# One DLRM tower kernel: the last chunk's tiles in another order, with packing spread over queues

## The chip, the cores and the metric

The kernel runs on one NeuronCore of a Trainium2 chip. The metric is the device time of one execution in microseconds (us), the median over runs. The core has TensorE (PE, matmuls), VectorE (DVE), ScalarE (ACT), GpSimd (POOL) and SyncE (SP), each with an instruction stream of its own that it executes in order; DMA transfers are issued from SP, ACT and POOL.

## The reference, cut to what matters

```python
e = stack([tbl_f[ids[:, f]] for f in range(50)], axis=1)      # (2048, 50, 16), f32
gram = einsum('bid,bjd->bij', e, e)
z = gram[:, I, J]                                             # 1225 pairs i < j
h = concatenate([z, dense_ctx], axis=1)                       # (2048, 1241)
h = maximum(h @ W_top1 + b_top1, 0)                           # 512
h = maximum(h @ W_top2 + b_top2, 0)                           # 256
y = h @ W_top3                                                # (2048, 1)
```

For each of 2048 samples, 50 embedding rows of 16 numbers are looked up, all 1225 pairwise dot products formed, and these with 16 dense numbers go through three layers.

## The kernel before

**Tiles.** The 2048 samples are 16 tiles of 128 (`TILE`), in four chunks (`NCH`) of four tiles (`TPC`). Rows of 21 large tables are gathered by GpSimd with one indirect DMA for each table and tile (L363, 336 in all); the 29 small tables are looked up by one-hot matmuls, a chunk ahead (L388, L541). The last chunk (tiles 12 to 15, `c = NCH - 1`) has no lookups beside it any more, and in the program each engine's code for it stands by itself, after its loops.

**A tile's way.** Its stages, with the functions and lines:

- `split_rows` (DVE, L432) splits the gathered rows into a high and a low half in f16, and `turn` (L459, the instruction at L466) transposes them in two instructions.
- `dots` (PE, L549) forms the pair products in four steps e = 0 to 3 of 64 small matmuls into `gram_ps` (four PSUM banks). Each step overwrites the PSUM region of the step before, so it waits for `gram_copied`.
- `copy_dots` (ACT, L653, the instruction at L663) evacuates one step, 114 x 784 elements, into `gram` in SBUF.
- `pack` (SP, L284) moves the products to the layout of the first layer, `z`: nine pieces (`PIECES`) for each of two sides, 18 DMAs (L294), and one DMA for the dense numbers (L295). Pieces 0 to 3 are large (121, 91, 61 and 30 KB), pieces 4 to 8 have 6 KB.
- `split_products`: ACT makes the high f16 half of z (L703, called z_hi here), then DVE the low half (L426, z_lo), and `z_split` is counted up.
- `mlp` (PE, L578): the first layer in five parts g = 0 to 4 (132 matmuls, L574), layer 2 at `L2_STEP` (16 f32 matmuls, L597), layer 3 at `L3_STEP` (4 matmuls, L605). `copy_mlp` (ACT, L706) applies the biases and relu after each (L713 in two parts, L719) and copies and stores y (L726, L728).

**The order in the last chunk.** DVE runs for each t: z_lo of tile t-2, `split_rows(t)`, `turn(t)`; then the z_lo of the last two. PE runs for each tile i: the four dots steps of tile i, with layer 3 of tile i-2 after the first, then the first layer and layer 2 of tile i-1. ACT runs for each i: z_hi of tile i-1, the four evacuations of tile i (with y of i-2 among them), the relus of tile i-1. SP packs tile after tile, both sides; only for the last tile ACT issues side 1 itself (L798 to L800), once its evacuations are done, ahead of the relus of tile 14. So PE multiplies tile i-1 while SP packs tile i.

GpSimd issues gathers without a break and waits only for buffers and for dots three tiles back; `gram`, `turned`, `z` and `z_parts` have two buffers each (t % 2). The tail of PE's order, where i is the tile:

```python
for i in range(TPC):
    for g in range(8):
        dots(c, i, g)
        if g == 1:
            mlp(c, i - 2, L3_STEP)
    for g in range(L3_STEP):
        mlp(c, i - 1, g)
```

## Time and profile before

| | |
|---|---|
| Median of 3 runs | 507.5 us (504.69 to 508.44) |
| The profiled execution | 508.43 us |
| Its span in the profile | 506.6 us |
| PE busy / weight loads | 339.6 us (67%) / 317.0 us (63%) |
| DVE busy | 213.0 us (42%) |
| ACT busy | 163.0 us (32%) |
| POOL busy | 350.9 us (69%) |

The span is the time from the first to the last instruction of the profiled execution, and its microseconds count from its start. Busy shares are averages over stages with different limits. A row of a timeline merges like instructions in a row: its start, how long they took together, engine, line, operation, what is written and read, how many (x), and in brackets how long the engine had been idle before it and what ended that. SPq and ACTq are the instructions with which SP and ACT issue DMAs.

### The profile page before, as it was taken

To read this page: it belongs to the slowest core of one execution; us is meant where nothing else is said; L and a number is where in the kernel's file an instruction comes from. 1 tells how busy PE (TensorE), PEld (TensorE's weight loads), DVE (VectorE), ACT (ScalarE), POOL (GpSimd) and SP (SyncE) were. 2 spreads that over 40 slices of the span, in tenths; PEclk is the share of its full clock that TensorE was granted. 3 is DMA by queue.
4 is the path that set the end of the run, shared out by engine and by line. 5 is a ranking of instruction groups with operands and counts; after the bars stand their busy time and mean duration, and the time that the engine had idled before them with its cause. 6 is when DMAs were issued, how large, how long until landed. Compare 5 with 4: busy or idle time off the path is not lost.

```text
span 506.6 us, 18809 instructions
## 1 busy us (share of the span) xinstructions
PE 339.6 (67%) x8592; PEld 317.0 (63%) x8592; DVE 213.0 (42%) x351; ACT 163.0 (32%) x293; POOL 350.9 (69%) x342
## 2 busy tenths in 40 slices
PE   1676456377787869494877858495875666574767
PEld 1665445276776868493866758385864656474767
DVE  3698996161618172442537181615040221313110
ACT  2347222314342323223550514223431313131321
POOL 5777877777777777777777777777777777770000
PEclk9788678578777988788797979785789585867588
DMA  7965122323332313241232331211212121211200
GB/s 217 410 216 137 49 91 60 80 46 93 62 99 44 111 35 88 35 121 33 48 98 53 94 60 24 56 15 33 39 30 41 34 38 34 37 35 32 53 6 1
DMA packets 63135, 36.55 MB, mean 72 GB/s; under 512 B 52160, under 2 KB 58704, under 8 KB 62928
## 3 DMA queue, kind: packets, MB, share of 16 engines
q1 hardware_dynamic: 50580, 32.06, 21.0%
q0 software_dynamic: 10752, 2.77, 6.3%
q8 instruction: 67, 1.10, 0.9%
q10 hardware_dynamic: 1724, 0.52, 0.4%
q14 instruction: 12, 0.10, 0.1%
HBM read 24.26 MB, written 0.13 MB: 48 GB/s over the span
## 4 chain that ended last, share of the span: by engine, by line
POOL 40%; issue 16%; PE 12%; SPq 10%; DVE 8%; DMA 8%; ACT 5%; ACTq 0%; DVEq 0%; POOLq 0%
POOL emb L363 40%; SPq L294 10%; PE mlp_ps L574 7%; DMA ids_bc<-ids_dram 4%; DVE onehot L388 3%; PE gram_ps L564 3%; ACT gram L663 3%; DMA z_both<-gram 2%; PE mlp_ps L597 1%; DVE turned L466 1%; DVE w_sb L514 1%; DMA emb<-tbl,gidx 1%; DVE z_both L426 1%; PE look_ps L541 1%; ACT z_both L703 1%
## 5 line engine op out<-in xcount | busy, mean ns | idle before, releaser
L363 POOL DMA_INDIRECT emb<-tbl,gidx x336 | 350.4, 1043 | 104.8 <-issue 100.5
L574 PE MATMUL mlp_ps<-z_both,w_sb 127*128 127x128 f16 x2112 | 159.8, 248 | 9.5 <-DVE z_both L426 9.0
L574 PEld LDWEIGHTS mlp_ps<-z_both,w_sb 127*128 127x128 f16 x2112 | 151.0, 114 | 12.9 <-DVE z_both L426 10.5
L564 PE MATMUL gram_ps<-turned 32*64 32x50 f16 x4096 | 56.5, 211 | 105.8 <-ACT gram L663 62.0
L564 PEld LDWEIGHTS gram_ps<-turned 32*64 32x64 f16 x4096 | 45.5, 120 | 117.4 <-ACT gram L663 65.7
L388 DVE TENSOR_SCALAR onehot<-ids_bc,rows 125x2048 f16<-125x2048 f16 (+1 forms) x144 | 93.5, 695 | 44.0 <-PE look_ps L541 36.2
L541 PE MATMUL look_ps<-parts,onehot 125*128 125x64 f16 x1836 | 77.4, 206 | 39.1 <-DVE onehot L388 24.7
L541 PEld LDWEIGHTS look_ps<-parts,onehot 125*128 125x128 f16 x1836 | 71.1, 107 | 43.1 <-issue 19.2
L663 ACT ACTIVATE gram<-gram_ps 114x784 f32<-114x784 f32 x64 | 52.6, 822 | 59.6 <-PE gram_ps L564 59.5
L443 DVE TENSOR_SCALAR split<-emb 128x160 f16<-128x160 f32 (+1 forms) x32 | 6.9, 264 | 134.3 <-DMA emb<-tbl,gidx 134.3
L713 ACT ACTIVATE h<-mlp_ps,b_sb 128x128 f32<-128x128 f32 x64 | 20.0, 364 | 131.1 <-PE mlp_ps L574 123.4
L426 DVE SCALAR_TENSOR_TENSOR z_both<-z_both 127x1408 f16<-127x1408 f32 x16 | 25.9, 1616 | 71.8 <-ACT z_both L703 71.8
L466 DVE STREAM_TRANSPOSE turned<-split 128x800 uint32<-128x800 uint32 x32 | 51.1, 1677 | 0.5
L679 ACT ACTIVATE looked<-look_ps 128x1024 f16<-128x1024 f32 (+1 forms) x28 | 26.8, 956 | 45.4 <-PE look_ps L541 45.4
L597 PE MATMUL mlp_ps<-h,w_sb 128*128 128x128 f32 x256 | 37.5, 306 | 0.0
L597 PEld LDWEIGHTS mlp_ps<-h,w_sb 128*128 128x128 f32 x256 | 34.6, 216 | 0.4
L703 ACT ACTIVATE z_both<-z_both 127x1408 f16<-127x1408 f32 x16 | 22.0, 1374 | 35.2 <-DMA z_both<-gram 18.9
L691 ACT ACTIVATE split<-looked 128x256 f16<-128x256 f16 (+1 forms) x60 | 21.6, 429 | 10.3 <-DVE turned L466 10.3
L719 ACT ACTIVATE h<-mlp_ps,b_sb 128x128 f32<-128x128 f32 x32 | 10.0, 364 | 40.8 <-PE mlp_ps L597 40.8
L605 PE MATMUL mlp_ps<-h,w_sb 128*128 128x128 f32 x64 | 12.4, 321 | 5.8 <-ACT h L719 5.8
L406 DVE COPY_PREDICATED looked<-odd,looked 128x128 uint32<-128x128 int32 (+1 forms) x60 | 14.4, 286 | 1.9 <-ACT looked L679 1.8
L605 PEld LDWEIGHTS mlp_ps<-h,w_sb 128*128 128x128 f32 x64 | 9.2, 206 | 7.9 <-ACT h L719 7.8
(25 smaller groups left out, 71.0 us busy)
## 6 DMA issues: line engine op xcount, KB each, us to landing
ids_bc<-ids_dram SPq DMA_DIRECT2D x28, 512.0 KB
emb<-tbl,gidx POOLq DMA_INDIRECT x336
z_both<-gram SPq DMA_DIRECT2D x31, 121.0 KB
z_both<-w SPq DMA_DIRECT2D x1, 2816.0 KB
z_both<-gram SPq DMA_DIRECT2D x31, 90.8 KB
z_both<-gram SPq DMA_DIRECT2D x155, 6.2 KB
z_both<-gram SPq DMA_DIRECT2D x31, 60.5 KB
gram<-small SPq DMA_DIRECT2D x2, 512.0 KB, 4.9
```

The lines of the kernel that those rows point to most:

```text
L294: sp.dma_start(out, src).then_inc(packed[t % 2], 16)
L363: pool.indirect_dma_start(emb[:, t % TPC, f, :], None, big[f], bass.IndirectOffsetOnAxis(ap=gidx[:, t, f:f + 1], axis=0)).then_inc(gathere ...
L388: nc.vector.tensor_scalar(onehot[0:TP, (SOFF[q] + k) % RING, 0:cnt, :], ids_bc[0:TP, q % IDS_BUFS, 0:cnt, :], rows[0:TP, size, k:k + 1], N ...
L426: nc.vector.scalar_tensor_tensor(z_parts[0:KP, t % 2, 1, :, :], z[0:KP, t % 2, :, :], ZSCALE, z_parts[0:KP, t % 2, 0, :, :], ALU.mult, ALU ...
L466: nc.vector.transpose(out, src[:, :, w0:w0 + WORDS]).then_inc(turned_ready, 1)
L541: last = nc.tensor.matmul(banks[q % len(banks)][:, j % GRP // 2, at:at + width], onehot[0:TP, (SOFF[q] + k) % RING, j % GRP, t * TILE:(t + ...
L564: last = nc.tensor.matmul(gram_ps[STEP * a:STEP * (a + 1), r, i * NF:(i + 1) * NF], turned[p, t % 2, b * NF:b * NF + STEP], buf[p, t % 2, ...
L574: return nc.tensor.matmul(mlp_ps[n // 2][:, n % 2, :], w1_sb[0:KP, k, w, n * 128:(n + 1) * 128], z_parts[0:KP, t % 2, x, k, :], start=(k = ...
L597: last = nc.tensor.matmul(mlp_ps[0][:, o, :], w2_sb[:, n, o * 128:(o + 1) * 128], h1[:, n, :], start=(n == 0 and o == 0), stop=(n == N1 - ...
L663: nc.scalar.activation(out, src, ACT.Copy, scale=1.0 / (SCALE * SCALE)).then_inc(gram_copied, 1)
L679: nc.scalar.activation(out, src, ACT.Copy).then_inc(looked_ready, 1)
L703: nc.scalar.activation(z_parts[0:KP, t % 2, 0, :, :], z[0:KP, t % 2, :, :], ACT.Copy, scale=ZSCALE)\
```

## The change

Only the last chunk is changed. `gram_copied_dve` and `packed_pool` are new semaphores; `evacuation` gives the source and target of an evacuation for some of the four PSUM banks.

- **PE**: after the slot with the dots of tile 11, all of tile 10's layers and the first layer of tile 11. Then for each t: dots steps 0 to 3 of tile t, with layer 2 of t-1 after step 0 and layer 3 of t-1 after step 1, then the first layer of tile t. Each dots step waits for both halves of the evacuation before it.
- **ACT**: for each t: evacuations of banks 0 and 1 (with relu of layer 2 and y of t-1 after the first two), then it issues side 1 of the pack (nine DMAs), z_hi of t, the relus of the first layer of t.
- **DVE**: z_lo of tiles 10 and 11 first; then for each t: `split_rows`, `turn`, evacuations of banks 2 and 3 (`tensor_scalar`), z_lo of t.
- **SP**: side 0 of each pack and the dense numbers.
- **The last tile**: SP and ACT issue pieces 0 to 5 of their side, GpSimd pieces 6 to 8 of both sides, six DMAs, after its gathers. z_hi and z_lo are made in two parts (k 0 to 4, k 5 to 10), and the first layer runs over the first part for all of its outputs, then over the second.

```diff
@@ shared
+LAST_KS = (slice(0, ST // 2), slice(ST // 2, ST))
+        gram_copied_dve = sem("gram_copied_dve")
+        packed_pool = sem("packed_pool")
+        def evacuation(t, e, ks):
+            rows_used = STEP + NF
+            src = gram_ps[0:rows_used, ks, 0:SLOTS * NF].rearrange("p k (b j) -> p j k b", j=NF)[:, 0:NCOL]
+            n = COLS // EVACS
+            out = gram[0:rows_used, t % 2, :].rearrange("p (j b) -> p j b", b=COLS)[:, :, e * n:(e + 1) * n]\
+                .rearrange("p j (k b) -> p j k b", k=Q)[:, :, ks, :]
+            return out, src
@@ sync
-            def pack(c, t, sides=range(TWO)):
+            def pack(c, t, sides=range(TWO), last=False):
...
+                if last:
+                    sp.wait_ge(gram_copied_dve, EVACS * (t + 1))
                 for a in sides:
-                    for piece in PIECES:
+                    for piece in PIECES[:6] if last and t == TPC - 1 else PIECES:
...
-            for i in range(2 * TPC):
-                half_slot(NCH - 1, i, True, False, last=True)
-            pack(NCH - 1, TPC - 1, (0,))
+            pack(NCH - 1, -1)
+            for t in range(TPC):
+                pack(NCH - 1, t, (0,), last=True)
@@ gpsimd, behind all gathers
+            t = TPC - 1
+            pool.wait_ge(z_split, (NCH - 1) * TPC + (t - 1 + Z_CREDIT))
+            pool.wait_ge(gram_copied, EVACS * NTILES + EVAC_CREDIT)
+            pool.wait_ge(gram_copied_dve, EVACS * TPC)
+            for piece in PIECES[6:]:
+                for a in range(TWO):
+                    out, src = piece_of(piece, t, a)
+                    pool.dma_start(out, src).then_inc(packed_pool, 16)
@@ vector
+            def copy_dots(t, e):
+                if e == 0:
+                    dve.wait_ge(packed[t % 2], (NCH - 1) * (TPC // 2 * PIECE_INC) + PIECE_INC * (t // 2 + 1))
+                dve.wait_ge(gram_done, (NCH - 1) * (EVACS * TPC) + (EVACS * t + e + 1 + GRAM_CREDIT))
+                out, src = evacuation(t, e, slice(2, Q))
+                nc.vector.tensor_scalar(out, src, 1.0 / (SCALE * SCALE), None, ALU.mult).then_inc(gram_copied_dve, 1)
...
-            for t in range(TPC):
-                slot(NCH - 1, t, True, False)
-            split_products(NCH - 1, TPC - 2)
-            split_products(NCH - 1, TPC - 1)
+            c = NCH - 1
+            split_products(c, -2)
+            split_products(c, -1)
+            for t in range(TPC):
+                split_rows(c, t)
+                turn(c, t)
+                for e in range(EVACS):
+                    copy_dots(t, e)
+                if t < TPC - 1:
+                    split_products(c, t)
+            for part, ks in enumerate(LAST_KS):
+                split_products(c, TPC - 1, part, ks)
@@ tensor
+                if last and EVACS * t + e > 0:
+                    pe.wait_ge(gram_copied_dve, EVACS * t + e)
...
-            for g in range(L3_STEP):
+            for g in (*range(FEED), L2_STEP, L3_STEP):
                 mlp(c, -2, g)
-            for i in range(TPC):
-                for g in range(8):
-                    dots(c, i, g)
-                    if g == 1:
-                        mlp(c, i - 2, L3_STEP)
-                for g in range(L3_STEP):
-                    mlp(c, i - 1, g)
-            mlp(c, t - 1, L3_STEP)
-
-            for g in (*range(FEED), L2_STEP, L3_STEP):
+            for g in range(FEED):
+                mlp(c, -1, g)
+            for t in range(TPC):
+                for e in range(EVACS):
+                    dots(c, t, e, last=True)
+                    if e < 2:
+                        mlp(c, t - 1, (L2_STEP, L3_STEP)[e])
+                if t < TPC - 1:
+                    for g in range(FEED):
+                        mlp(c, t, g)
+
+            for part, ks in enumerate(LAST_KS):
+                pe.wait_ge(z_split, NTILES + part + Z_CREDIT)
+                for n in range(N1):
...
+                    for k in range(ks.start, ks.stop):
+                        for w, x in ((0, 0), (0, 1), (1, 0)):
+                            last = nc.tensor.matmul(mlp_ps[n // 2][:, n % 2, :], ...)
+                    if part == 1 and n % 2 == 1:
+                        last.then_inc(mlp_done, 1)
+            for g in (L2_STEP, L3_STEP):
                 mlp(c, t, g)
@@ scalar
+            def pack(t):
+                act.wait_ge(z_split, (NCH - 1) * TPC + (t - 1 + Z_CREDIT))
+                act.wait_ge(gram_copied, (NCH - 1) * (EVACS * TPC) + (EVACS * t + EVACS + EVAC_CREDIT))
+                act.wait_ge(gram_copied_dve, EVACS * (t + 1))
+                for piece in PIECES[:6] if t == TPC - 1 else PIECES:
+                    out, src = piece_of(piece, t, 1)
+                    act.dma_start(out, src).then_inc(packed[t % 2], 16)
...
+            for g in range(8):
                 copy_mlp(c, -2, g)
-            for i in range(TPC):
-                split_products(c, i - 1)
...
+            split_products(c, -1)
+            for g in range(FEED):
+                copy_mlp(c, -1, g)
+            for t in range(TPC):
+                for e in range(EVACS):
+                    copy_dots(c, t, e, slice(0, 2))
+                    if e < 2:
+                        copy_mlp(c, t - 1, (L2_STEP, L3_STEP)[e])
+                pack(t)
+                for ks in LAST_KS if t == TPC - 1 else (slice(0, ST),):
+                    split_products(c, t, ks)
+                for g in range(FEED):
+                    copy_mlp(c, t, g)
+            for g in (L2_STEP, L3_STEP):
+                copy_mlp(c, TPC - 1, g)
```

## Rows read from the trace of the kernel before

**Rows 1.** The page, busy tenths of GpSimd in 40 slices of the span.

```profile
POOL 5777877777777777777777777777777777770000
```

**Rows 2.** The chain of waits from 345 to 507 us, its shares by line.

```profile
by line: SPq L294 32.8%; PE mlp_ps L574 17.9%; issue 10.2%; ACT gram L663 9.0%; PE gram_ps L564 8.7%; DMA z_both<-gram 5.1%; PE mlp_ps L597 4.3%; DVE z_both L426 1.9%; ACT z_both L703 1.7%; DMA emb<-tbl,gidx 1.4%; DVE turned L466 1.0%; PE m
```

**Rows 3.** SP's timeline, 360 to 507 us: start, us, what.

```profile
375.85 14.74 SPq L294 DMA_DIRECT2D z_both<-gram  x18
...
390.64 0.68 SPq L295 DMA_DIRECT2D z_both<-dense  x1
...
400.56 14.74 SPq L294 DMA_DIRECT2D z_both<-gram  x18
...
475.31 7.38 SPq L294 DMA_DIRECT2D z_both<-gram  x9
```

**Rows 4.** ACT's timeline, 340 to 507 us.

```profile
392.79 1.38 ACT L703 ACTIVATE z_both<-z_both 127x1408 f16<-127x1408 f32 x1 [7.00 <-DMA z_both<-gram]
...
395.78 0.82 ACT L663 ACTIVATE gram<-gram_ps 114x784 f32<-114x784 f32 x1 [0.76 <-PE gram_ps L564]
...
475.38 7.59 ACTq L800 DMA_DIRECT2D z_both<-gram  x9
```

**Rows 5.** DVE's timeline, 340 to 507 us.

```profile
377.90 3.31 DVE L466 STREAM_TRANSPOSE turned<-split 128x800 uint32<-128x800 uint32 x2
...
394.19 1.63 DVE L426 SCALAR_TENSOR_TENSOR z_both<-z_both 127x1408 f16<-127x1408 f32 x1 [12.99 <-ACT z_both L703]
...
459.11 0.42 DVE L443 TENSOR_SCALAR split<-emb 128x160 f16<-128x160 f32 x2 [13.66 <-DMA emb<-tbl,gidx]
```

**Rows 6.** PE's timeline, 360 to 507 us.

```profile
375.71 7.54 PE L574 MATMUL mlp_ps<-z_both,w_sb 127*128 127x128 f16 x132
...
396.65 0.81 PE L564 MATMUL gram_ps<-turned 32*64 32x50 f16 x64 [0.92 <-ACT gram L663]
...
399.39 9.93 PE L574 MATMUL mlp_ps<-z_both,w_sb 127*128 127x128 f16 x132
...
409.16 2.04 PE L597 MATMUL mlp_ps<-h,w_sb 128*128 128x128 f32 x16
...
412.34 0.71 PE L605 MATMUL mlp_ps<-h,w_sb 128*128 128x128 f32 x4
...
449.02 9.05 PE L574 MATMUL mlp_ps<-z_both,w_sb 127*128 127x128 f16 x132
...
491.41 9.99 PE L574 MATMUL mlp_ps<-z_both,w_sb 127*128 127x128 f16 x132 [3.79 <-DVE z_both L426]
```

**Rows 7.** Stretches: us, busy time and count by engine, granted clock, DMA share, GB/s.

```profile
375.70:379.00 3.30, 3.30 (x61) 3.29 (x60) 2.81 (x7) 0.39 (x2) 2.39 (x4) 1.00 0.34 70
...
491.40:494.00 2.60, 2.59 (x25) 2.59 (x26) 0.00 (x0) 0.00 (x0) 0.00 (x0) 0.50 0.00 0
...
497.00:499.00 2.00, 2.00 (x39) 2.00 (x37) 0.00 (x0) 0.63 (x2) 0.00 (x0) 1.00 0.03 8
```

**Rows 8.** Stretches as above, for the DMA share of one-queue and split packs.

```profile
375.80:390.60 14.80, 10.78 (x217) 10.33 (x215) 5.02 (x8) 2.17 (x8) 11.15 (x13) 1.00 0.28 55
...
478.00:479.00 1.00, 1.00 (x13) 1.00 (x11) 0.00 (x0) 0.00 (x0) 0.00 (x0) 0.50 0.84 190
...
484.00:485.00 1.00, 1.00 (x14) 1.00 (x11) 0.00 (x0) 0.63 (x2) 0.00 (x0) 1.00 0.03 8
```

**Rows 9.** GpSimd's timeline, 340 to 507 us; the second row is its last.

```profile
444.25 2.02 POOL L363 DMA_INDIRECT emb<-tbl,gidx  x1 [0.30 <-issue]
...
455.32 0.95 POOL L363 DMA_INDIRECT emb<-tbl,gidx  x1 [0.30 <-issue]
```

**Rows 10.** Groups of instructions by line and shape: busy us, mean ns, idle before.

```profile
L443 DVE TENSOR_SCALAR split<-emb 128x160 f16<-128x160 f32 x16 | 4.1, 258 | 134.3 <-DMA emb<-tbl,gidx 134.3
...
L663 ACT ACTIVATE gram<-gram_ps 114x784 f32<-114x784 f32 x64 | 52.6, 822 | 59.6 <-PE gram_ps L564 59.5
...
L713 ACT ACTIVATE h<-mlp_ps,b_sb 128x128 f32<-128x128 f32 x64 | 20.0, 364 | 131.1 <-PE mlp_ps L574 123.4 <-issue 7.7
```

More of the change, by code:

```diff
@@ L296, in pack, with half_slot @@
                              dense[:, :, bass.ds(c * CHUNK + t * TILE, TILE)]).then_inc(dense_in[t % 2], 16)
-            def half_slot(c, i, before, load, last=False):
-                if i == 0 and not last:
+            def half_slot(c, i, before, load):
+                if i == 0:
                     load_sample_ids(c + 1)
@@ L421, in compare_and_pick, with split_products @@
                     pick(n, SOFF.index(s - RING) - 1)
[L423 to L427 removed]
+            def split_products(c, t, part=0, ks=slice(0, ST)):
+                dve.wait_ge(z_hi, c * TPC + (t + 1) + part)
+                nc.vector.scalar_tensor_tensor(z_parts[0:KP, t % 2, 1, ks, :], z[0:KP, t % 2, ks, :], ZSCALE,
+                                               z_parts[0:KP, t % 2, 0, ks, :], ALU.mult, ALU.subtract)\
                     .then_inc(z_split, 1)
+            def copy_dots(t, e):
[4 more added lines that the diff above has]
+                nc.vector.tensor_scalar(out, src, 1.0 / (SCALE * SCALE), None, ALU.mult).then_inc(gram_copied_dve, 1)
             STEPS = 3
@@ L466, in turn, with slot @@
                     nc.vector.transpose(out, src[:, :, w0:w0 + WORDS]).then_inc(turned_ready, 1)
-            def slot(c, t, before, more):
+            def slot(c, t, before):
                 mine = range(t * PER_SLOT, (t + 1) * PER_SLOT)
-                if more:
-                    for s in mine[:EARLY]:
-                        compare_and_pick(c + 1, s)
-                if more:
-                    for s in mine[EARLY:]:
-                        compare_and_pick(c + 1, s)
-                else:
-                    split_products(c, t - 2)
+                for s in mine:
+                    compare_and_pick(c + 1, s)
                 split_rows(c, t)
                 turn(c, t)
-                if more and (before or t >= 2):
+                if before or t >= 2:
                     split_products(c, t - 2)
-                if more and t == TPC - 1:
+                if t == TPC - 1:
                     for q in range(NG):
@@ L508, in _ @@
             for t in range(TPC):
-                slot(0, t, False, True)
+                slot(0, t, False)
                 if t == 0:
@@ L610, in slot @@
                 for g in range(8):
-                    if before or t >= 1:
-                        dots(c, t - 1, g)
+                    if g % 2 == 0 and (before or t >= 1):
+                        dots(c, t - 1, g // 2)
                     if before or t >= 3:
@@ L633, in _ @@
                     slot(c, t, True, True)
-            c, t = NCH - 1, TPC - 1
+            c = NCH - 1
             slot(c, 0, True, False)
-            for g in range(L3_STEP):
+            for g in (*range(FEED), L2_STEP, L3_STEP):
                 mlp(c, -2, g)
-            for i in range(TPC):
-                for g in range(8):
-                    dots(c, i, g)
-                    if g == 1:
-                        mlp(c, i - 2, L3_STEP)
-                for g in range(L3_STEP):
-                    mlp(c, i - 1, g)
-            mlp(c, t - 1, L3_STEP)
-            for g in (*range(FEED), L2_STEP, L3_STEP):
+            for g in range(FEED):
[11 more added lines that the diff above has]
+                for n in range(N1):
+                    if part == 0 and n % 2 == 0:
+                        pe.wait_ge(mlp_copied, c * (4 * TPC) + (4 * t + n // 2 - 1 + MLPE_CREDIT))
+                    for k in range(ks.start, ks.stop):
+                        for w, x in ((0, 0), (0, 1), (1, 0)):
+                            last = nc.tensor.matmul(mlp_ps[n // 2][:, n % 2, :],
+                                                    w1_sb[0:KP, k, w, n * 128:(n + 1) * 128],
+                                                    z_parts[0:KP, t % 2, x, k, :],
+                                                    start=(n % 2 == 0 and k == 0 and w + x == 0),
+                                                    stop=(k == ST - 1 and w == 1), skip_group_check=True)
+                    if part == 1 and n % 2 == 1:
+                        last.then_inc(mlp_done, 1)
+            for g in (L2_STEP, L3_STEP):
                 mlp(c, t, g)
@@ L652, in _, with copy_dots @@
         def _(act):
-            def copy_dots(c, t, e):
+            def copy_dots(c, t, e, ks=slice(0, Q)):
                 if e == 0:
```

46 lines of the change are left out of this document (10 added, 36 removed).

## The prediction, made before the changed kernel ran

> **What bounds the kernel now.** I read the page first. GpSimd's gathers fill nearly every slice of the span until the last four, where it stands idle [rows 1]; the last gather is issued at 455.32 and ends at 456.27 [rows 9]. So until then the rate of gathers sets the pace, and behind it comes a drain. The edit touches only the last chunk (tiles 12 to 15), so I then asked for the chain of waits from 345 us on: the queue of SyncE that packs (L294) holds 33% of it, more than anything else, then the first layer on TensorE with 18% [rows 2]. Third came the timelines of SP, ACT, DVE and PE in that stretch. In SP's, the reader is to see a beat: packs of tiles 11 to 15 begin at 375.85, 400.56 and so on to 475.31, four steps of 24.87 us on average [rows 3]. One step is: pack 14.74 + dense 0.68, about 1.5 until they land and ACT's high half z_hi begins (390.64 + 0.68 = 391.32, begun 392.79), z_hi 1.38, then four rounds of pair products and evacuation, some 6.5 [rows 3, 4]. TensorE's first layer of the tile before (9 to 10 us) lies *beside* the pack: it runs from 399.39, the pack from 400.56 [rows 3, 6]. That overlap is what the reader must keep in mind.
>
> The order of before thus is a pipeline two tiles deep: SP packs tile t while TensorE multiplies t-1. The last gathers are read at 459.11 [rows 5]; the span ends 47.5 us later.
>
> **The change, part by part.** The anchor is the end of z_lo of tile 11, 394.19 + 1.63 = 395.82 [rows 5]: what precedes it (SP's 18 packs of tile 11, its landing, ACT's z_hi at 392.79) keeps its order and its queue.
>
> *Order on TensorE.* The last chunk becomes: dots(t) in four steps, with layers 2 and 3 of t-1 in the first two, then first layer of t, which waits for z_split of t. TensorE executes in order, so behind that wait stand the dots of t+1, and behind these the evacuations and packs of t+1. All of a tile's stages now lie one after another. Its period has four terms.
>
> - a) From the end of a first layer to the last evacuation. Four dots at about 0.95 (0.81 when alone [rows 6]), layer 2 at 2.04 and layer 3 at 0.71 [rows 6]. The evacuations are halved between ACT and DVE. An ACT half of 392 elements: by the rows with 784 elements (822 ns) and 128 elements (364 ns) the slope is 0.70 ns, so 0.55 us; DVE has no row that reads PSUM, and I bound it by the line through 160 elements (258 ns) and 1408 elements (1.63 us), 0.51 us, and by the whole ACT copy, 0.82, above [rows 5, 10]. The nearer kind of work is the line, I take 0.55. The first two halves hide behind layers 2 and 3; those of steps 2 and 3 are exposed, step 1 partly behind layer 3. Working along: dots 0.95, layer 2 to 2.9, dots to 3.85, ACT copy to 4.45 and layer 3 to 4.6, dots to 5.5, copy 6.1, dots 7.05, copy: 7.7 us. (Lower end, dots 0.81 throughout: 6.9.)
> - b) The pack. Nine pieces on SP with dense, nine on ACT. The last tile of before shows this split already: SP 7.38, ACT 7.59 [rows 3, 4]. SP's dense adds 0.68 plus waits, and 1.5 to land: z_hi begins 9.75 after the last evacuation, against 17.2 for one queue. Gain in this term 7.4. That the wires allow it: over one-queue packs the DMA engines are 28% busy, 4.1 us of work, and in the split pack they peak at 0.84 around 478.5 and are at 0.03 by 484 [rows 8]. The Trainium skill (DMA: Bandwidth & Descriptors, Issuing engines are not separate DMA queues) says that issuing from several engines saves only the issuing time; by it this term could stay at 17.2 where transfers, not issues, were the limit, which [rows 8] speak against.
> - c) z_hi then z_lo: 392.79 to 395.82 and 0.05 to the first matmul, 3.1 us [rows 4, 5].
> - d) The first layer, 132 matmuls. Before shows 7.54 where the clock stood at 1.00 from the start, and 9.93, 9.05, 9.99 where it began at 0.50 [rows 6, 7]. In the row with 9.99 TensorE had stood idle only 3.8 us before; in the new order it stands idle in b and c, 12.85 us. I take 10.0, lower end 7.54. (The half-clock part runs at 2.60/25 = 104 ns a matmul, the rest at 51 [rows 7].) The Trainium skill (TensorE: Matmul & The Clock Gate, Part 1: The HAM clock gate) has an idle TensorE fall to 1.2 GHz, against this change, which makes the gap; by it each first layer pays 10.0, by the 7.54 row the sum would be 5 x 2.46 = 12.3 us less.
>
> Period: 7.7 + 9.75 + 3.1 + 10.0 = 30.55, against 24.87 now.
>
> *DVE.* split_rows and turn of tile 12 move behind z_lo of tile 11. Before, that turn ran at 377.90 for 3.31 [rows 5]; now it begins after 395.82, and with some 1.8 of splitting ends near 401. It is hidden by the first layer of tile 11 (395.87 to 405.87); without that cover it would cost 5.1. Tiles 13 to 15 turn beside the first layer before theirs, too; tile 15's rows are there at 459.11 and wait. DVE's evacuations may slow a gather's descriptors, but the gathers end at 456.27 and are needed about 486, a slack near 27 us: nothing.
>
> *SP, ACT and GpSimd queues.* ACT issues nine DMAs a tile and stands for 7.59 us in them; behind stand z_hi (which waits for them anyway) and the relus, whose matmuls come later: nothing. GpSimd's six pieces stand behind its gathers, long over.
>
> *Last tile.* Pieces 0 to 5 on SP and ACT: 6 x 0.82 + 0.68 + 1.6 = 7.2 on SP, the lower end. GpSimd's six have no row of their kind; the nearest is a gather at 0.95 with 0.30 between, and 2.84 from its end to the first reader (456.27 to 459.11): 6 x 1.25 - 0.3 + 2.84 = 10.0 [rows 5, 9]. A gather that took 2.02 [rows 9] would make it 14.7. I take 10.0, so the third queue gains nothing over 9.75. In halves, z_hi and z_lo of 640 elements (0.7 and 0.8) free the first layer after 1.6 instead of 3.1. Then 10.0 and, from 501.4 to the span's end at 506.6, 5.2.
>
> *The sum.* First layer of 11: 395.87 + 10.0 = 405.87. Three periods: + 91.65 = 497.52, the first layer of tile 14 ended. Last tile: + 7.7 + 10.0 + 1.6 + 10.0 + 5.2 = 532.0, against 506.6: **25.4 us more**. Seen from the other side: before needs 99.5 us from 375.85 to the last pack at 475.31, the new order needs 129.4 to reach it (505.2); the end after it shrinks from 31.3 to 26.8. The tile that ends last gets quicker, and it starts 30 us later.
>
> The profiled execution took 508.43 us with a span of 506.6; the median of three is 507.5 (504.69 to 508.44). 507.5 + 25.4 = 532.9; I say 532.
>
> **The rivals.**
> 1. *TensorE finds its clock high.* All five first layers at 7.54, 5 x 2.46 = 12.3 less: 520. For it, only the 375.71 row, which came straight behind other matmuls; against it, every layer after a gap [rows 6, 7].
> 2. *The clock never rises in a layer.* 132 x 0.104 = 13.7 each: 532 + 18.5 = 550. Against it: it rose within each layer shown.
> 3. *Evacuation and GpSimd's issues dearer.* DVE's halves at 0.82 or a little more in three exposed rounds of four tiles, 3 us, plus 4.7 for slow issues on GpSimd: 540.
> 4. *Splitting the pack brings nothing*, because the transfers set its length: 7.4 more in three periods and about 7 in the last: 561. By [rows 8] unlikely. It is the case in which the rule of the Trainium skill named under b would decide.
> 5. *Faster: the drain is ruled by the last tile alone.* If the three periods were short enough that tile 15 is turned at 459.1 + 5.1 before TensorE is free, the end would be 464.2 + 7.7 + 10.0 + 1.6 + 10.0 + 5.2 = 498.7, with the offset 500. That needs the last pack at 471.9, so periods of at most (471.9 - 413.6)/3 = 19.4 us; it breaks even with before at 22.1 us. The lower ends of all four terms give 6.9 + 9.6 + 3.0 + 7.54 = 27.0. Something in the order must overlap that I read as serial.
> 6. *Nothing measurable*: the same oversight in part, periods near 22 to 23 us: 507.
>
> **How the numbers follow.** Forecast 0.76, rival 1 0.06, rival 2 0.03, rival 3 0.08, rival 4 0.02, rival 5 0.02, rival 6 0.03. All lower ends together, 395.87 + 7.54 + 3 x 27.0 + 6.9 + 7.2 + 1.6 + 7.54 + 5.2 = 512.9, still lie 6 us above before, more than 1%, about what a measurement of this kernel can tell from no change. So faster has rival 5 alone, 0.02, the same within 1% rival 6, 0.03, slower 0.95. First layers at 9.05 with dots at 0.81 would give 532 - 4.8 - 3.2 = 524; the range reaches below that to rival 1, a little under it, and above to rival 3: 519 to 540. Outside it are rivals 2, 4, 5 and 6, 0.10 in all.
>
> **What would show it.** In the changed kernel's timelines: packs on SP beginning about 30 us apart (413.6, 444, 475, 505), each 7.4 long; ACTq rows of nine beside them; ACT's z_hi 9.7 after each; first layers of 10 us directly after z_lo, with TensorE idle for 13 us before them at clock 0.50; the longest wait that of PE at L574 for z_lo; the last first layer starting 1.6 after z_hi; the gathers' end unmoved near 456. The forecast is wrong if PE rows of dots(t+1) appear inside the pack of t, if the first layer takes 7.5, if z_hi follows the last evacuation by clearly other than 9.7, or if the GpSimd pieces land far later than 10.

## The result, and the profile after

| | before | after |
|---|---|---|
| Median | 506.12 us (504.20 to 508.44, 10 runs) | 528.95 us (527.27 to 530.75, 10 runs) |
| The profiled execution's span | 506.6 us | 529.5 us |
| Ratio | | 1.0448, 95% interval 1.0422 to 1.0475 |

The changed kernel is 4.5% slower, 22.8 us. The forecast was 532 (519 to 540), slower. Both profiled executions (508.43 and 531.27 us) lie 2.3 us above their medians, so the two spans differ by 22.9 us, as the medians do. Lines of the changed kernel have other numbers: the pack is L308 (SP), L761 (ACT) and L399 (GpSimd), the first layer L606 and for the last tile L690, evacuations L708 (ACT) and L459 (DVE), z_hi L751, z_lo L449.

The chain of waits of after, from 345 us to the end, its shares by line:

```profile
by line: PE mlp_ps L606 26.5%; SPq L308 21.7%; PE mlp_ps L629 7.0%; PE gram_ps L596 7.0%; DMA z_both<-dense 5.8%; PE mlp_ps L690 4.9%; DVE z_both L449 4.8%; issue 4.7%; ACT z_both L751 4.1%; DVE gram L459 2.8%; PE mlp_ps L637 1.5%; POOL emb
```

Against [rows 2] the first layer has gone from 17.9% to 26.5% and L690 with 4.9% beside it, the pack from 32.8% down to 21.7%. Before, the chain ran through SP's issuing for the packs of tiles 11 to 14, with the first layers of tiles 11 to 13 hidden beside it; only those of tiles 14 and 15 stood in it whole. Now the packs and the first layers of tiles 12 to 15 all stand in it, one after the other.

SP's timeline of after:

```profile
415.00 7.36 SPq L308 DMA_DIRECT2D z_both<-gram  x9
...
445.54 7.69 SPq L308 DMA_DIRECT2D z_both<-gram  x9
...
475.78 7.36 SPq L308 DMA_DIRECT2D z_both<-gram  x9
...
505.98 5.35 SPq L308 DMA_DIRECT2D z_both<-gram  x6
```

Packs begin 30.54, 30.24 and 30.20 us apart, 7.4 to 7.7 long, where those of [rows 3] were 24.87 apart and 14.7 long. PE's timeline of after (in brackets the idle time before and what ended it):

```profile
397.22 9.96 PE L606 MATMUL mlp_ps<-z_both,w_sb 127*128 127x128 f16 x132 [9.33 <-DVE z_both L449]
...
427.87 9.99 PE L606 MATMUL mlp_ps<-z_both,w_sb 127*128 127x128 f16 x132 [13.90 <-DVE z_both L449]
...
458.53 10.02 PE L606 MATMUL mlp_ps<-z_both,w_sb 127*128 127x128 f16 x132 [13.71 <-DVE z_both L449]
...
488.44 10.40 PE L606 MATMUL mlp_ps<-z_both,w_sb 127*128 127x128 f16 x132 [13.38 <-DVE z_both L449]
...
504.53 0.75 PE L596 MATMUL gram_ps<-turned 32*64 32x50 f16 x64 [1.03 <-DVE gram L459]
...
515.27 9.00 PE L690 MATMUL mlp_ps<-z_both,w_sb 127*128 127x128 f16 x132 [9.99 <-DVE z_both L449]
```

Each first layer stands directly behind z_lo. Those of tiles 12 to 14 have 13.4 to 13.9 us of nothing before them and take 10.0 to 10.4 us; the last has 9.99 and takes 9.00. Before, the layers of tiles 11 to 14 followed without idle time, because dots stood ahead of them and the pack ran beside them. What TensorE's clock does, by three stretches, the first in a gap, the other two in the last first layer (us, busy times, granted clock third from the end, DMA share, GB/s):

```profile
478.00:479.00 1.00, 0.00 (x0) 0.00 (x0) 0.00 (x0) 0.00 (x0) 0.00 (x0) 0.50 0.82 185
...
515.30:518.00 2.70, 2.70 (x26) 2.70 (x27) 0.79 (x1) 0.00 (x0) 0.00 (x0) 0.50 0.00 0
...
520.00:524.00 4.00, 4.00 (x75) 4.00 (x73) 0.00 (x0) 0.63 (x2) 0.00 (x0) 1.00 0.00 0
```

Clock 0.50 (1.2 GHz) in the idle stretch and at the start of the layer, 1.00 (2.4 GHz) at its end: 26 matmuls in 2.70 us, then 75 in 4.00. The Trainium skill (TensorE: Matmul & The Clock Gate, Part 1: The HAM clock gate) has an idle TensorE at 1.2 GHz; the trace agrees.

ACT's and GpSimd's timelines of after, z_hi of tile 12 and 15 and the issues of the last tile:

```profile
415.02 7.93 ACTq L761 DMA_DIRECT2D z_both<-gram  x9
...
424.78 1.38 ACT L751 ACTIVATE z_both<-z_both 127x1408 f16<-127x1408 f32 x1 [9.94 <-DMA z_both<-dense]
...
506.00 5.19 ACTq L761 DMA_DIRECT2D z_both<-gram  x6
...
513.62 1.47 ACT L751 ACTIVATE z_both<-z_both 127x640 f16<-127x640 f32 x2 [7.80 <-DMA z_both<-dense]
```

```profile
456.42 0.94 POOL L377 DMA_INDIRECT emb<-tbl,gidx  x1 [0.30 <-issue]
...
506.68 3.50 POOL L399 DMA_DIRECT2D z_both<-gram  x6 [49.32 <-DVE gram L459]
```

z_hi begins 9.78 after the pack's start for tile 12, 7.64 for tile 15. GpSimd's six pieces are issued in 3.50 us, and its gathers end at 457.36, 1.1 us later than before (456.27 in [rows 9]); its unchanged pack of tile 11 begins 1.3 us later too.

### The profile page after: what moved, and what is told of

Same layout as the page of the kernel before. It is cut to its first block, busy times and chain, and to the rows that moved or that the text cites. A ratio compares the mean times of both kernels' runs of the same rounds, so it can differ in the third digit from the quotient of the medians.

```text
span 529.5 us, 18854 instructions
## 1 busy us (share of the span) xinstructions
PE 332.6 (63%) x8592; PEld 312.6 (59%) x8592; DVE 221.0 (42%) x368; ACT 158.7 (30%) x294; POOL 355.3 (67%) x348
## 4 chain that ended last, share of the span: by engine, by line
POOL 41%; PE 17%; issue 14%; DVE 9%; SPq 8%; DMA 7%; ACT 3%; ACTq 0%; POOLq 0%; DVEq 0%
POOL emb L377 41%; PE mlp_ps L606 9%; SPq L308 8%; DMA ids_bc<-ids_dram 4%; DVE onehot L411 3%; PE mlp_ps L629 2%; PE gram_ps L596 2%; DMA z_both<-dense 2%; PE mlp_ps L690 2%; DVE z_both L449 2%; ACT z_both L751 1%; DVE w_sb L539 1%; DVE gram L459 1%; DVE turned L497 1%; PE look_ps L575 1%
## 5 line engine op out<-in xcount | busy, mean ns | idle before, releaser
L606 PE MATMUL mlp_ps<-z_both,w_sb 127*128 127x128 f16 x1980 | 149.0, 247 | 55.9 <-DVE z_both L449 55.5
L606 PEld LDWEIGHTS mlp_ps<-z_both,w_sb 127*128 127x128 f16 x1980 | 141.1, 114 | 59.2 <-DVE z_both L449 57.2
L596 PE MATMUL gram_ps<-turned 32*64 32x50 f16 x4096 | 52.3, 203 | 79.6 <-DVE turned L497 46.7
L596 PEld LDWEIGHTS gram_ps<-turned 32*64 32x64 f16 x4096 | 42.7, 112 | 89.1 <-DVE turned L497 45.1
L708 ACT ACTIVATE gram<-gram_ps 114x784 f32<-114x784 f32 (+1 forms) x64 | 47.4, 741 | 64.0 <-PE gram_ps L596 63.8
L449 DVE SCALAR_TENSOR_TENSOR z_both<-z_both 127x1408 f16<-127x1408 f32 (+2 forms) x17 | 25.9, 1531 | 79.2 <-ACT z_both L751 79.2
L751 ACT ACTIVATE z_both<-z_both 127x1408 f16<-127x1408 f32 (+2 forms) x17 | 22.1, 1305 | 51.6 <-DMA z_both<-dense 51.6
L399 POOL DMA_DIRECT2D z_both<-gram x6 | 3.5, 602 | 49.3 <-DVE gram L459 49.3
L629 PEld LDWEIGHTS mlp_ps<-h,w_sb 128*128 128x128 f32 x256 | 34.4, 216 | 0.5
L459 DVE TENSOR_SCALAR gram<-gram_ps 114x392 f32<-114x392 f32 x16 | 9.1, 566 | 43.0 <-PE gram_ps L596 43.0
L637 PE MATMUL mlp_ps<-h,w_sb 128*128 128x128 f32 x64 | 12.1, 314 | 5.8 <-ACT h L776 5.5
```

What stands on the lines that cost most here:

```text
L449: nc.vector.scalar_tensor_tensor(z_parts[0:KP, t % 2, 1, ks, :], z[0:KP, t % 2, ks, :], ZSCALE, z_parts[0:KP, t % 2, 0, ks, :], ALU.mult, ...
L596: last = nc.tensor.matmul(gram_ps[STEP * a:STEP * (a + 1), r, i * NF:(i + 1) * NF], turned[p, t % 2, b * NF:b * NF + STEP], buf[p, t % 2, ...
L606: return nc.tensor.matmul(mlp_ps[n // 2][:, n % 2, :], w1_sb[0:KP, k, w, n * 128:(n + 1) * 128], z_parts[0:KP, t % 2, x, k, :], start=(k = ...
L629: last = nc.tensor.matmul(mlp_ps[0][:, o, :], w2_sb[:, n, o * 128:(o + 1) * 128], h1[:, n, :], start=(n == 0 and o == 0), stop=(n == N1 - ...
L708: nc.scalar.activation(out, src, ACT.Copy, scale=1.0 / (SCALE * SCALE)).then_inc(gram_copied, 1)
L751: nc.scalar.activation(z_parts[0:KP, t % 2, 0, ks, :], z[0:KP, t % 2, ks, :], ACT.Copy, scale=ZSCALE)\
```

## The experiments

The theory: the loss is the order. A tile's evacuation, pack, z and first layer stand in one line, a period of 30.2 to 30.5 us against 24.87, and what the change gains in the pack and in the last tile does not make up for it. Rival 1: the loss is the low clock of the first layers. Rival 2: packing from several queues or evacuating on two engines costs. All ratios are to the kernel before run on the same chip; the changed kernel's own is 1.0448. It was not run again beside the versions below, so it is compared with them by the ratios.

### The order undone, the rest kept (pipe)

The first layer of t-1 behind the dots of t again, except for the last tile; ACT and DVE follow that order.

```diff
@@ tensor (for t in range(TPC))
                 for e in range(EVACS):
                     dots(c, t, e, last=True)
-                    if e < 2:
+                    if 0 < t < TPC - 1 and e == 0:
+                        mlp(c, t - 2, L3_STEP)
+                    if t == TPC - 1 and e < 2:
                         mlp(c, t - 1, (L2_STEP, L3_STEP)[e])
                 if t < TPC - 1:
-                    for g in range(FEED):
-                        mlp(c, t, g)
+                    for g in (*range(FEED), L2_STEP):
+                        mlp(c, t - 1, g)
+                if t == TPC - 2:
+                    mlp(c, t - 1, L3_STEP)
+                    for g in range(FEED):
+                        mlp(c, t, g)
```

> The changed kernel with one thing undone, the order: the first layer of t-1 stands behind the dots of t again, so TensorE multiplies while the pack of t runs (only for the last tile does the order of the change stay: first layer of 14, then dots of 15). Packing from two queues, evacuation on two engines, third queue and halves at the end are kept. Theory (the loss is that a tile's stages stand in one line, period 30.2 us): the period falls below the spacing of the gathers, tile 15 is turned at about 464 and its last evacuation is near 473 instead of 506, the span ends near 497, so 495 to 501 us, faster than before by 1 to 2%. Rival 1 (the cold clock of the first layers is the loss): the layers still begin cold, so within 3 us of the change, 526 to 529. Rival 2 (evacuation on two engines or packing from two queues cost more than they look): also 520 or more.

Measured: 501.14 us (497.93 to 503.06, 4 runs), ratio 0.9876 (0.9825 to 0.9927). Undoing the order alone takes 28 us off and makes the kernel faster than before by 1.2%. SP's and PE's timelines of pipe:

```profile
396.14 7.36 SPq L308 DMA_DIRECT2D z_both<-gram  x9
...
418.34 7.36 SPq L308 DMA_DIRECT2D z_both<-gram  x9
...
444.03 7.36 SPq L308 DMA_DIRECT2D z_both<-gram  x9
...
476.32 5.35 SPq L308 DMA_DIRECT2D z_both<-gram  x6
```

```profile
417.37 5.90 PE L609 MATMUL mlp_ps<-z_both,w_sb 127*128 127x128 f16 x79
...
426.77 4.55 PE L609 MATMUL mlp_ps<-z_both,w_sb 127*128 127x128 f16 x47 [0.60 <-issue]
...
443.24 6.47 PE L609 MATMUL mlp_ps<-z_both,w_sb 127*128 127x128 f16 x79
...
453.11 4.91 PE L609 MATMUL mlp_ps<-z_both,w_sb 127*128 127x128 f16 x47 [0.47 <-issue]
...
461.67 7.54 PE L609 MATMUL mlp_ps<-z_both,w_sb 127*128 127x128 f16 x132 [0.34 <-DVE z_both L449]
...
485.67 10.36 PE L698 MATMUL mlp_ps<-z_both,w_sb 127*128 127x128 f16 x132 [10.08 <-DVE z_both L449]
```

The packs are 22.2, 25.7 and 32.3 us apart now: tile 15 is packed from 476.3 instead of 506.0, and the first layer of tile 12 (417.37) begins before its neighbour's pack (418.34). Tile 14 waits for its gathered rows; tile 15, whose rows are turned by 466.0, still waits for tile 14's first layer, which ends at 469.2. Rivals 1 and 2 fall: the split pack and the two-engine evacuation are all in here, and four of the five first layers still begin at granted clock 0.50 (that of tile 14 begins at 1.00 and takes 7.54). It ended 4 us later than I expected. The first layers of tiles 12 and 13 took 13.9 and 14.8 us, with gaps, and z_hi of tile 14 stands on ACT behind the relus of tile 13: it began at 458.58, 14.55 after its pack's start instead of 9.8. More on the gaps below.

### The clock held (warm)

```diff
+            def warm(n):
+                for _ in range(n):
+                    nc.tensor.matmul(look_ps[:, 0, 0:128], w1_sb[0:KP, 0, 0, 0:128], w1_sb[0:KP, 0, 0, 0:128],
+                                     start=True, stop=True, skip_group_check=True)
...
+            pe.wait_ge(looked_ready, NCH * NG + OH_CREDIT)
+            warm(130)
             for g in range(FEED):
                 mlp(c, -1, g)
...
+                warm(210 if t < TPC - 1 else 140)
                 if t < TPC - 1:
                     for g in range(FEED):
```

> The changed kernel with matmuls without use ahead of each of the last five first layers (130, 210 x3, 140 of 128 columns, into a PSUM bank that nobody reads any more), so that TensorE's clock stands at its full level when the layer begins. They should end before z_lo does. Theory (serial order; the clock is one term of it): each first layer takes 7.5 instead of 10.0 to 10.4 and 9.0, 2.5 us less each, 12 in all: 517, still 11 above before. Rival 1 (cold clock is the loss): back to 506. Should the layers stay at 10, the filler did not hold the clock.

Measured: 522.36 us (521.02 to 524.78), ratio 1.032 (1.0267 to 1.0373). PE's timeline of warm, the filler (L653) and the layers:

```profile
470.63 11.90 PE L653 MATMUL look_ps<-w_sb 127*128 127x128 f16 x210
...
484.22 7.54 PE L606 MATMUL mlp_ps<-z_both,w_sb 127*128 127x128 f16 x132 [1.69 <-DVE z_both L449]
...
498.02 7.99 PE L653 MATMUL look_ps<-w_sb 127*128 127x128 f16 x140
...
508.36 7.54 PE L698 MATMUL mlp_ps<-z_both,w_sb 127*128 127x128 f16 x132 [2.34 <-DVE z_both L449]
```

All five first layers took 7.53 or 7.54. That should give 2.4 + 2.5 + 2.5 + 2.9 + 1.5 = 11.7 us; the medians differ by 6.6 and the ratios by 1.3% (6.5 us). The rest is lost where the filler overran: z_lo of tiles 12 and 13 was done at 422.75 and 453.64, and the layers began at 426.11 and 456.74, 6.4 us late together, 11.7 - 6.4 = 5.3. The filler itself had gaps there, 4.4 us of idle time that nothing in the program ended; why is taken up below. The one period in which the filler did not get in the way, from the pack of tile 14 (471.43) to that of 15 (498.81), was 27.4 us, still above 24.87. So with a filler that never overran, some 516 us would be left by this account, 9 above before, an estimate. The clock is a term of the loss, not the loss. Rival 1 falls again.

Nor is the low clock new with the change. The layers of before that followed dots without idle time began at 0.50 too:

```profile
399.40:402.00 2.60, 2.60 (x30) 2.60 (x26) 0.00 (x0) 0.82 (x1) 1.95 (x3) 0.50 0.08 6
```

The five first layers of tiles 11 to 15 took 48.5 us together in before (9.93, 9.48, 9.05, 10.02, 9.99) and 49.4 in the changed kernel. What changed is that they stand on the path.

### One queue inside the serial order (one_queue)

```diff
@@ sync
-                pack(NCH - 1, t, (0,), last=True)
+                pack(NCH - 1, t, last=True)
@@ scalar, gpsimd
-                pack(t)
-            for piece in PIECES[6:]:
-                ...
```

> The changed kernel with all packs issued by SP alone, 18 pieces and dense, the last tile too (no ACT, no GpSimd issues). It prices the split packing inside the serial order. Theory: z_hi begins 17.2 after the last evacuation instead of 9.8 in three periods (7.4 each) and instead of 7.6 in the last tile (9.6): 32 more, 561. Rival (DMA transfers, not issues, set the length of a pack; then splitting it gains nothing): 529 to 532.

Measured: 560.07 us (558.53 to 560.95), ratio 1.1057 (1.101 to 1.1105), as expected to 1 us. SP's timeline of one_queue:

```profile
414.01 14.73 SPq L308 DMA_DIRECT2D z_both<-gram  x18
...
451.10 14.84 SPq L308 DMA_DIRECT2D z_both<-gram  x18
```

z_hi of tile 12 began at 431.07, 17.06 after the pack; periods are 37.1, 37.2 and 36.9. So a pack's length goes by the issuing of its pieces, about 0.82 us each, and splitting it is worth 7.3 us a tile in this order, where it is on the path. The Trainium skill (DMA: Bandwidth & Descriptors, Issuing engines are not separate DMA queues) says several engines save only the time of issuing; here that time was most of the term, 14.73 and 0.68 for the dense numbers out of 17.06.

### The split pack alone, in the order of before (before_split_pack)

```diff
@@ sync, scalar of the kernel before
-                    pack(c, i // 2 - 1)
+                    pack(c, i // 2 - 1, (0,) if last and i > 1 else range(TWO))
...
-                if i == t:
-                    act.wait_ge(z_split, c * TPC + (t - 1 + Z_CREDIT))
+                act.wait_ge(z_split, c * TPC + (i - 1 + Z_CREDIT))
```

ACT's nine pieces follow for every tile of the last chunk, not only for the last.

> The kernel before with one part of the change alone: ACT issues side 1 of the packs of tiles 12 to 14 too, as it did for tile 15. Order, evacuation and the rest stay. Theory (SP's issuing set the beat of 24.9 us, and the order hid the first layers): the beat is now that of the gathers, tile 15's last evacuation at about 471 instead of 475, end 4 to 5 us earlier, 501 to 503. ACT's nine issues hold back the relus by up to 7.6 us; if that is on the path, the gain goes: 506. Rival (transfers set the length): no gain, 506.

Measured: 502.18 us (500.13 to 505.18, 10 runs), ratio 0.9922 (0.9891 to 0.9953). This part of the change is a gain of 0.8% by itself. The last pack began at 470.45 instead of 475.31, and the span ended at 500.8.

### The third queue (two_queue_last), ACT alone evacuating (act_evac), the halves (no_halves)

```diff
@@ two_queue_last: the last tile like the others
-                    for piece in PIECES[:6] if last and t == TPC - 1 else PIECES:
+                    for piece in PIECES:
@@ act_evac: no evacuation on DVE
-                for e in range(EVACS):
-                    copy_dots(t, e)
...
-                    copy_dots(c, t, e, slice(0, 2))
+                    copy_dots(c, t, e)
@@ no_halves
-LAST_KS = (slice(0, ST // 2), slice(ST // 2, ST))
+LAST_KS = (slice(0, ST),)
```

> The changed kernel with the last tile's pack from SP and ACT alone, nine pieces each, as in its other tiles. It prices the third queue, which I had at nothing (10.0 against 9.75 to z_hi). In the changed kernel z_hi began 7.64 after the last evacuation, so: z_hi at 9.8 instead of 7.6 and 2.1 us more in all, 531; by my forecast's step, no difference, 529.

Measured: 531.94 us (531.22 to 534.98), ratio 1.0495 (1.0444 to 1.0546). ACT's timeline of two_queue_last shows z_hi at 513.80, 10.21 after the pack's start at 503.59:

```profile
513.80 1.47 ACT L747 ACTIVATE z_both<-z_both 127x640 f16<-127x640 f32 x2 [10.36 <-DMA z_both<-dense]
```

The third queue is worth 2.57 us in this trace (10.21 against 7.64), of which some 0.5 is SP issuing its nine pieces in 7.91 us here instead of 7.36. Over whole runs the step, 0.5%, lies within the intervals.

> The changed kernel with ACT alone evacuating all four banks (784 elements, 0.82 us each), as before; DVE has no part in it. It prices the halving of the evacuations within the serial order. Halves take 0.50 and 0.57; exposed are steps 2 and 3, and step 1 in part, so 0.25 to 0.3 us for each of two to three steps in four tiles: 2 to 3.5 us more, 531 to 532. Rival: the change's loss lies in the two engines' evacuation, then this is faster than 529.

Measured: 529.4 us (528.76 to 531.28), ratio 1.0439 (1.0395 to 1.0482): no difference to the change. From the end of a first layer to the next pack it took 8.26, 8.48, 7.48 and 7.44 us for tiles 12 to 15, the change 7.82, 7.68, 7.23 and 7.14, so the halves of evacuation save 0.25 to 0.8 a tile, 1.8 in the four, which this many runs can't tell, and my 2 to 3.5 us more did not show as a time. In the profiled execution, 2.3 us shorter than the changed kernel's, other terms cover them: the first layers of tiles 11 to 14 were 2.4 us shorter together, the last one 1.4 longer, and the first layer of tile 11 began 2.7 earlier. The rival (the two-engine evacuation is the loss) would have shown in the rows, and is out.

> The changed kernel with the last tile's z_hi, z_lo and first layer in one part instead of two. It prices the halves. By the forecast's step the first matmul begins 3.1 after z_hi's start instead of 1.65, so 1.45 more; and the last first layer took 9.0 in the changed kernel against 10.0 to 10.4 of the others: if that is due to the halves, 1 more on top, 531.5; if it is chance, 530.4.

Measured: 531.83 us (529.3 to 533.61), ratio 1.0481 (1.0402 to 1.056), inconclusive as a time. In the trace the last first layer begins 10.74 after the pack's start instead of 9.29, the 1.45 expected, and takes 9.79. First layers of the last chunk that begin at the low clock and have no gaps lie between 8.9 and 10.4 in all runs, so the 9.00 of the change is no mark of the halves.

### The gaps beside a split pack (pipe_stagger, pipe_one_queue_14)

PE's timeline of pipe between the two rows of tile 13's layer above has these:

```profile
450.08 0.33 PE L609 MATMUL mlp_ps<-z_both,w_sb 127*128 127x128 f16 x3 [0.36 <-issue]
...
451.64 0.27 PE L609 MATMUL mlp_ps<-z_both,w_sb 127*128 127x128 f16 x2 [1.23 <-issue]
...
452.43 0.22 PE L609 MATMUL mlp_ps<-z_both,w_sb 127*128 127x128 f16 x1 [0.52 <-issue]
```

Matmuls come one to three at a time, with idle times of 0.36 to 1.23 us that nothing in the program ended ("issue"), at full clock. Two experiments on pipe:

```diff
@@ pipe_stagger: ACT's small pieces ahead of its large ones
-                for piece in PIECES[:6] if t == TPC - 1 else PIECES:
+                for piece in PIECES[:6] if t == TPC - 1 else PIECES[::-1]:
@@ pipe_one_queue_14: tile 14's pack from SP alone
-                pack(NCH - 1, t, (0,), last=True)
+                pack(NCH - 1, t, range(TWO) if t == 2 else (0,), last=True)
...
-                pack(t)
+                if t != 2:
+                    pack(t)
```

> The kernel of pipe, in which ACT issues its pieces of tiles 12 to 14 from the last to the first, small ones ahead, so that the two queues' large pieces (121, 91 KB) don't start together. In pipe the first layers of tiles 12 and 13 took 13.9 and 14.7 us instead of 10, with matmuls coming one or two at a time just after a burst in which the DMA engines stood at 0.84. Theory A (the pile of large pieces behind one another starves TensorE): the gaps shrink, the layers come to 10 to 11 us, first layer of 14 begins 3 to 4 us earlier than in pipe, end 497 to 499. Theory B (any split pack beside gathers does it, whatever its order): layers stay at 14, end at 501 as in pipe.

Measured: 501.71 us (496.2 to 502.84), ratio 0.9847 (0.9779 to 0.9914), as pipe. The layer of tile 12 took 8.92, that of tile 13 15.1 with gaps. Both expectations hold for one layer each. pipe_stagger_warm, below, packs these tiles in the same way: its layer of tile 12 took 11.6 with gaps, that of tile 13 14.5. So small pieces first don't end the gaps; whether they lessen them stays open.

> pipe with the pack of tile 14 alone issued by SP only, 18 pieces; packs of 12 and 13 stay split. Theory (TensorE loses time beside a split pack while gathers run): the first layer of tile 13, which runs beside this pack, takes 9 to 10.5 us instead of 14.7, while that of tile 12 beside the split pack of 13 keeps its gaps. Rival (the gaps come from the order of the program on TensorE, such as its instructions being fetched there): it takes 14 to 15 as in pipe. The pack's later end, 17.2 instead of 9.8, costs about what the shorter layer gives, 500 to 506.

Measured: 505.61 us (505.17 to 509.61, 8 runs), ratio 1.0007 (0.9965 to 1.0049). PE's timeline of pipe_one_queue_14, the layers of tile 12 (three pieces) and of 13:

```profile
417.19 8.87 PE L609 MATMUL mlp_ps<-z_both,w_sb 127*128 127x128 f16 x105
...
427.76 2.24 PE L609 MATMUL mlp_ps<-z_both,w_sb 127*128 127x128 f16 x23 [0.76 <-issue]
...
441.82 9.74 PE L609 MATMUL mlp_ps<-z_both,w_sb 127*128 127x128 f16 x132
```

With SP alone packing beside it, tile 13's layer takes 9.74 us in one piece; tile 12's, beside the split pack of 13, has its gaps. The program on TensorE is the same as in pipe, so the gaps inside first layers go with the split pack and not with the place in the program, by one profiled execution each. The later pack costs more than the layer gives back.

### Versions meant to be faster (pipe_stagger_warm, hybrid_warm)

```diff
@@ pipe_stagger_warm: pipe_stagger, and ahead of tile 15's first layer
+            pe.wait_ge(looked_ready, NCH * NG + OH_CREDIT)
+            warm(140)
@@ hybrid_warm: tensor, tiles 12 and 13 overlapped, 14 and 15 in one go
+                if t < 2:
+                    for g in (*range(FEED), L2_STEP):
+                        mlp(c, t - 1, g)
+                if t == 1:
+                    mlp(c, 0, L3_STEP)
+                    for g in range(FEED):
+                        mlp(c, 1, g)
+                if t == 2:
+                    warm(200)
+                    for g in range(FEED):
+                        mlp(c, 2, g)
```

> pipe_stagger with 140 matmuls without use ahead of tile 15's first layer, where TensorE stands idle for 10 us. If the clock was a term of the sum there too, that layer takes 7.5 instead of 9.0 to 10.4, and the end comes 2.5 us earlier than in pipe_stagger, 494.5 to 497. If it isn't, no difference.

Measured: 496.78 us (493.94 to 500.55), ratio 0.9778 (0.9706 to 0.9851), the lowest median of all, though its interval overlaps those of pipe and pipe_stagger: the order of before for three tiles, the split pack, the last tile in one go with its halves and third queue, and its first layer at 7.54. Against pipe_stagger's trace that layer is 2.4 us shorter, as expected; the other 1.6 of the 4.0 between the two spans came before it, where the programs don't differ.

> A version meant to beat the others: tiles 12 and 13 in the overlapped order, tiles 14 and 15 each in one go as in the change, so that no first layer but that of tile 12 runs beside a split pack, and filler matmuls ahead of the last two first layers. Theory (one go costs nothing where the tile before is already out of the way and the clock is held): first layer of 13 from about 430 to 440, last evacuation of 15 at 472 to 476, end 494 to 498, like pipe_stagger_warm or 2 us better. If serial order costs even for these two tiles: 500 or more.

Measured: 504.43 us (501.37 to 508.37, 10 runs), ratio 0.9945 (0.9905 to 0.9985); my estimate missed by 6 us. PE's timeline of hybrid_warm:

```profile
433.95 7.53 PE L609 MATMUL mlp_ps<-z_both,w_sb 127*128 127x128 f16 x132
...
457.97 8.04 PE L656 MATMUL look_ps<-w_sb 127*128 127x128 f16 x112 [0.85 <-issue]
...
465.85 7.53 PE L609 MATMUL mlp_ps<-z_both,w_sb 127*128 127x128 f16 x132
```

The filler, of a fixed number of matmuls, met the gaps of the split pack, and ran to 466.01, while z_lo of tile 14 was done at 461.82 (460.19 + 1.63): 4 us lost by my own means. Another part is the first layer of tile 13, at 433.95 instead of 430, behind a gapped layer of tile 12. But 504.43 less the 4 is still above 500, the mark at which serial order was to cost even for two tiles, and the last packs are 31.7 us apart. That reading is not excluded, and it fits pipe_stagger_warm being faster (0.9778 against 0.9945).

## Why the prediction was right, point by point

**Order on TensorE.** Right in its mechanism: three periods of 30.54, 30.24 and 30.20 against 30.55. pipe shows that this step alone carries the loss: with it undone and all else kept, the ratio falls from 1.0448 to 0.9876.

**Term a**, first layer's end to last evacuation, 7.7: measured 7.82, 7.68, 7.23, 7.14. DVE's evacuation from PSUM, which no row of before had, took 0.57, where the line through its other rows gives 0.51 and I took 0.55:

```profile
408.21 0.57 DVE L459 TENSOR_SCALAR gram<-gram_ps 114x392 f32<-114x392 f32 x1 [6.15 <-PE gram_ps L596]
```

**Term b**, the pack, 9.75: measured 9.78, 9.90, 9.57. one_queue has 17.0 to 17.2 on the other side (17.2 was a little high, the rows give 16.9 [rows 3, 4]), so rival 4 is out.

**Term c**, 3.1: 3.09 three times. **Term d**, 10.0: 9.96, 9.99, 10.02, 10.40, and 9.00 for the last. That the layers begin at the low clock, and that this is a term and not the cause, was right; warm shows 7.54 as the other end, and rival 1 did not occur. That it is the new gap which makes the clock low was wrong: the layers of before that followed dots at once began at 0.50 as well, and the 10.0 came out right because those rows were its source.

**DVE, queues**: right. turn of tile 12 ended at 402.05, hidden; the gathers' end didn't move.

**The last tile: a term mis-sized.** "I take 10.0, so the third queue gains nothing" was wrong. I priced GpSimd's plain pieces by its gathers, 1.25 us each; six took 3.50, about 0.6 each, and landed in 2.7 (the median of the six). So they were off the path, and z_hi came at 7.64, near the 7.2 I had as the lower end. This is 2.4 us, by far the largest single difference. The slow case I priced at 14.7 was also added wrongly: six issues of 2.02 with 0.30 between them and 2.84 to land make 16.5. It did not occur. The nearest row was of another kind of work; what makes a gather dearer to issue was not tried.

The rest balances. Against the sum of 532.0 for the span, 529.5: the anchor came 1.35 later (z_lo of tile 11 ended at 397.17; nothing before it is changed, so this is the scatter of executions), first layers + 0.4 and - 1.0 for the last, term a - 0.9, the pack of the last tile - 2.4. Sum - 2.5. So part of the closeness is luck: the late anchor and the short layers and evacuations nearly cancel.

**The rivals.** None came. pipe comes near what rival 5 said would be needed, tile 15 packed at 472, by another order (476.3), and ends near that rival's end (498.7 there, 501.2 here): the drain after the last gather can be short when tiles 12 to 14 are overlapped; in pipe only the last tile's stages stand in line.

## What to carry to other kernels

Shortening every stage of a tile and shortening the chain of tiles are two things: where a step waits for the end of its own tile's transfers, an in-order engine holds back the next tile's work, and the period is the sum of the stages instead of the longest of them. Run tiles overlapped as long as there is a next one. Finishing the last one in one go went with the fastest versions here, but no run tests that part alone. When a long stage of one tile runs beside the next tile's pack and nothing waits for it, it is hidden, as the first layers of tiles 11 to 13 were: an edit that moves it out from there must be charged its whole length.

## What the runs showed of the hardware that was not expected

**Gaps beside a split pack.** A pack issued from two queues left gaps in TensorE's work where gathers ran at the same time. First layers of 132 matmuls beside it took 12.1, 13.3 and 15.6 us in before_split_pack and 10.1, 13.9 and 14.8 in pipe; beside a pack from one queue 9.93, 9.48 and 9.05 in before and 9.74 in pipe_one_queue_14. Not every layer suffered: two of pipe_stagger took 9.47 and 8.92. Idle time inside these layers put down to "issue" was 6.0 us in before_split_pack and 5.3 in pipe; before shows none. Beside a split pack after the gathers had ended, layers had no gaps: the one from 474.30 in before took 10.02 (ACT issuing from 475.38 [rows 4]), the one from 469.44 in before_split_pack 9.35, and the filler from 470.63 in warm ran in one piece. The gaps begin when the burst of large pieces is ending. Stretches of pipe (as above, DMA share second from the end):

```profile
448.00:449.00 1.00, 1.00 (x22) 1.00 (x20) 0.00 (x0) 0.00 (x0) 0.90 (x1) 1.00 0.84 183
...
450.00:451.00 1.00, 0.33 (x3) 0.19 (x3) 0.00 (x0) 0.00 (x0) 0.69 (x2) 1.00 0.09 18
...
451.00:452.00 1.00, 0.27 (x2) 0.13 (x2) 0.00 (x0) 0.00 (x0) 0.69 (x2) 1.00 0.15 24
```

At 448 to 449 the DMA engines stand at 0.84 and TensorE runs 22 matmuls; at 450 to 452 they are at 0.09 and 0.15, and it gets 3 and 2. What TensorE lacks in those microseconds no record names.

**Gaps without any pack.** Some idle times of the same kind lie inside the 64 matmuls of a dots step, where no pack is being issued. In pipe one of 1.28 us stands ahead of the pack at 444.03, and pipe_one_queue_14 has it at the same matmul (1.24). In one_queue, which never splits a pack, one comes after the gathers had ended and ahead of the pack at 488.31:

```profile
441.02 0.68 PE L599 MATMUL gram_ps<-turned 32*64 32x50 f16 x51 [0.68 <-DVE gram L459]
442.98 0.33 PE L599 MATMUL gram_ps<-turned 32*64 32x50 f16 x13 [1.28 <-issue]
```

```profile
486.26 0.31 PE L592 MATMUL gram_ps<-turned 32*64 32x50 f16 x26 [0.71 <-DVE gram L455]
487.09 0.47 PE L592 MATMUL gram_ps<-turned 32*64 32x50 f16 x38 [0.51 <-issue]
```

The first two rows are of pipe, the others of one_queue, where the DMA engines' share was 0.00 from 486.5 to 487.1. The changed kernel has this gap after the same 26 matmuls of tile 14's last dots step (0.35 us), and no_halves and two_queue_last too (0.28 and 0.71). So these gaps are tied to a place in the program. That TensorE's instructions arrive late would fit both kinds: one_queue's page of the profile counts a DMA queue of the kind "instruction" (q8, 67 packets, 1.10 MB), so they do come by DMA. But no run tested it, and the cause stays open.

In the changed kernel the gaps cost only 0.6 us (0.25 and 0.35, in the dots of tiles 13 and 14), since TensorE has no work beside the packs: the serial order hides the fault of its own split pack.
